# Mask products on four row tiles, logits on two column tiles, and half of the softmax sums on GpSimd

## The chip, the cores and the metric

One core of one Trainium2 chip runs the whole program. The metric is the device time of an execution in microseconds. Lower is better.

## The reference, cut to what matters

Four layers over x of 2 x 1024 tokens with 256 features, each added to x. The change touches the first two.

```python
# 1: cross attention, 16 heads of 16, 77 context keys, masked
Q = norm(x) @ Wq.T + bq;  K = ctx @ Wk.T + bk;  V = ctx @ Wv.T + bv
scores = where(attn_mask, -inf, (Q @ K.T) / sqrt(16))      # per head, 1024 x 77
x = x + softmax(scores) @ V @ Wo.T + bo
# 2: experts with a choice inside groups of 16 tokens
grouped = norm(x).reshape(..., groups, 16, 256)
logits = einsum('btd,des->btes', grouped, controller) + tie       # 64 expert slots
perm = (logits == max(logits over the 16 tokens))                 # one token per slot
sel = einsum('btd,btes->besd', grouped, perm)
x = x + einsum('besd,btes->btd', relu(sel @ f1 + bias) @ f2, perm)
# 3: x = x + norm(x) @ W1.T + constants of ctx;  4: x = x + int8 linear of norm(x)
```

The mask used is the same for every query: it tells which of the 77 keys are valid, given as 2 x 1024 x 77 bytes.

## The kernel before

The tokens are 16 tiles of 128, T = 0 to 15, in 8 units u of two tiles. Five engines run their own fixed lists of steps, written out by hand at the end of each engine's block, and meet at semaphores. Nothing reorders them at run time: a step that waits holds every step behind it on its engine.

Up to the experts the steps of a unit are these. `turn_block`, `project` (TensorE) transpose the normalized x and make Q. `scores(T)` writes the 16 heads x 77 keys of a tile into four PSUM banks (pS4), four heads a bank: first the mask product (line 1361), which lays minus 2^100 on masked keys by one bf16 product of 77 keys by 308 columns for each bank, then eight products on four tiles of 32 rows (line 1365). VectorE takes the maximum (`peaks`, L903), subtracts it into SBUF (`shift`, L914); ScalarE exponentiates (L557); TensorE transposes the weights in three groups (`turn_weights`, L1376) and ScalarE copies them (L531). VectorE sums the weights of each head (`totals`, L922) and inverts (`invert`, L928); GpSimd spreads the inverses (`full_inverses`, L411). `values(u)` (L1401) runs on four tiles of 32 columns; `weigh`, `output` (L1415) and `residual` end the attention.

Routing: statistics (L855, L858) and root (GpSimd, L378, L380), `normalize_routing` (L867), `turn_routing`, `logits(u)` (L1437: two products of 256 tokens by 128 columns, the 64 slots twice over), `bias_logits` (L980), `best` (L987), `choose` (L998), `turn_permutation`, `permutation` (ScalarE). The token values are split in a high part (ScalarE, L585) and a low part (GpSimd, L402), and `gather(T)` (L1465) picks the tokens on two tiles of 64 rows. A fp32 product is two matmuls in the trace.

PSUM has eight banks. The four of pS4 serve the scores, one the values, and three work banks go round through `work_order`, a list of all items in the order in which they take a bank. Gathers of tiles from LATE on use the banks of the scores once these are done. SyncE issues nearly all loads in a fixed order; the experts' weights f1 go over the attention's buffers when `values(7)` is done, f2 when `output(7)` is.

## Time and profile before

| | us |
|---|---|
| median of 3 runs (236.18 to 239.08) | 237.78 |
| the profiled execution | 236.99 |
| its span, first to last instruction | 235.2 |
| TensorE / VectorE / ScalarE / GpSimd busy | 220.3 / 193.3 / 134.9 / 81.4 |

A busy TensorE is the union of its matmuls, which overlap. Its granted clock was 0.993 of full speed over the span. The experts' first product starts at 138.21 us. In the order of time the span has a start of loads and projections, a long stretch in which the 16 score blocks and all that hangs on them alternate (scores(4) begins at 34.44 us, values(7) at 118.68), a tail up to the experts, and the rest.

### The profile page before, as it was taken

The page shows a single profiled execution, that of the slowest core. Times are in us where ns is not written, and L with a number is a line of the kernel's source. Part 1 is how long each engine was busy: PE and PEld are TensorE (multiplying, and loading weights), DVE is VectorE, ACT ScalarE, POOL GpSimd, SP SyncE. Part 2 cuts the span into 40 slices and gives each one's busy share as a digit, 9 for nine tenths or more (in the row PEclk, how much of TensorE's full clock was granted, in tenths as well). Part 3 has the DMA queues.
Part 4 walks back from the last instruction along what each step waited for, and adds up shares of the span by engine and source line. Part 5 has one row for each costly group of instructions (what it writes and reads, how often), then busy time and mean ns, then how long its engine had stood idle before and what let it go on. Part 6 is the DMA issues. An engine that isn't in the chain of part 4 may idle for free.

```text
span 235.2 us, 5850 instructions
## 1 busy us (share of the span) xinstructions
PE 220.3 (94%) x2212; PEld 175.4 (75%) x2212; DVE 193.3 (82%) x392; ACT 134.9 (57%) x246; POOL 81.4 (35%) x115
## 2 busy tenths in 40 slices
PE   8699989999999999999999879999899999995894
PEld 6577767878787677777767679999767677784693
DVE  3699999999899999999968933288457899899694
ACT  2245676555577659586846952378865546432280
POOL 2141134720160505123543400020226859889200
PEclk9999999999999999999999999999999999999799
DMA  7990000000000000000029993010000000000037
GB/s 209 256 323 23 1 0 3 3 1 3 0 3 0 4 0 3 0 1 3 1 63 371 424 419 159 3 47 3 0 3 0 4 1 0 3 0 0 0 119 242
DMA packets 10208, 15.87 MB, mean 67 GB/s; under 512 B 1809, under 2 KB 8645, under 8 KB 9669
## 3 DMA queue, kind: packets, MB, share of 16 engines
q1 hardware_dynamic: 9277, 14.70, 18.0%
q10 hardware_dynamic: 904, 0.80, 1.1%
q8 instruction: 18, 0.29, 0.5%
q14 instruction: 9, 0.07, 0.1%
HBM read 13.40 MB, written 2.10 MB: 66 GB/s over the span
## 4 chain that ended last, share of the span: by engine, by line
PE 73%; DVE 13%; issue 5%; ACT 3%; DMA 3%; POOL 1%; SPq 1%; DVEq 0%; ACTq 0%
PE pW L1401 6%; PE pS L1714 6%; PE pS L1683 6%; PE pS L1376 5%; PE pS L1701 5%; PE pS L1365 4%; PE pS L1343 4%; PE pS L1725 3%; PE pS L1852 3%; PE pW L1415 3%; PE pS L1361 3%; PE pW L1746 3%; DVE arena L867 3%; PE pS L1465 3%; PE pS L1415 3%
## 5 line engine op out<-in xcount | busy, mean ns | idle before, releaser
L531 ACT COPY arena<-pS 128x512 f32<-128x512 f32 (+1 forms) x45 | 23.6, 543 | 14.9 <-PE pS L1376 10.8
L855 DVE BATCH_NORM_STATS2 st<-xres 128x6 f32<-128x256 f32 x64 | 23.9, 415 | 5.6 <-DMA xres<-in_x 4.9
L867 DVE TENSOR_SCALAR arena<-xres,mv,rstd 128x256 f32<-128x256 f32 x64 | 23.8, 416 | 2.1 <-POOL rstd L380 1.4
L378 POOL TENSOR_SCALAR var<-mv 128x2 f32<-128x2 f32 x32 | 7.6, 237 | 52.1 <-DVE mv L858 52.1
L778 ACT COPY arena<-pS 128x512 f32<-128x512 f32 x32 | 17.3, 592 | 13.5 <-PE pS L1714 13.0
L380 POOL TENSOR_TENSOR rstd<-var,mhalf 128x2 f32<-128x2 f32 x32 | 24.0, 749 | 2.7
L903 DVE TENSOR_REDUCE mx<-pS 128x16 f32<-128x1232 f32 x16 | 22.9, 1432 | 0.4 <-PE pS L1365 0.3
L914 DVE TENSOR_TENSOR arena<-pS,mx 128x1232 f32<-128x1232 f32 x16 | 22.8, 1427 | 0.3
L922 DVE TENSOR_REDUCE sm<-arena 128x16 f32<-128x1232 f32 x16 | 22.8, 1429 | 0.1
L557 ACT ACTIVATE arena<-arena 128x1232 f32<-128x1232 f32 x16 | 19.8, 1239 | 4.7 <-DVE arena L914 4.7
L531 ACT COPY arena<-pW 128x512 f32<-128x512 f32 (+1 forms) x27 | 14.5, 537 | 9.1 <-PE pW L1386 3.1
L411 POOL COPY arena<-rinv 128x512 f32<-128x512 f32 x8 | 4.9, 612 | 39.5 <-DVE rinv L928 39.5
L1714 PE MATMUL pS<-cst,sel 128*128 128x128 f32 x128 | 17.3, 277 | 0.9 <-DVE sel L1196 0.9
L1714 PEld LDWEIGHTS pS<-cst,sel 128*128 128x128 f32 x128 | 14.2, 141 | 5.3 <-issue 3.7
L531 ACT COPY sel<-pS 128x512 f32<-128x512 f32 x21 | 11.9, 592 | 7.1 <-PE pS L1465 7.0
L1746 PE MATMUL pW<-w_s,arena 128*128 128x256 f32 x64 | 15.4, 384 | 0.2 <-ACT arena L784 0.2
L1401 PE MATMUL pW<-arena 128*32 128x256 f32 x256 | 15.5, 382 | 0.2 <-issue 0.2
L1376 PE MATMUL pS<-cst,arena 128*128 128x128 f32 x101 | 15.5, 279 | 0.0
L1343 PE MATMUL pS<-arena 128*128 128x256 f32 x56 | 13.5, 383 | 1.8 <-ACT arena L531 1.8
L1683 PE MATMUL pS<-sel,arena 128*64 128x128 f32 x256 | 14.2, 273 | 1.0 <-DVE sel L971 1.0
L1683 PEld LDWEIGHTS pS<-sel,arena 128*64 128x64 f32 x256 | 14.0, 137 | 1.2 <-issue 1.2
L1191 DVE TENSOR_SCALAR arena<-pS,fb_s 128x128 f32<-128x128 f32 x16 | 4.5, 344 | 11.1 <-PE pS L1683 11.1
(133 smaller groups left out, 505.7 us busy)
## 6 DMA issues: line engine op xcount, KB each, us to landing
arena<-in_f SPq DMA_DIRECT2D x8, 512.0 KB, 7.7
arena<-in_f SPq DMA_DIRECT2D x4, 1024.0 KB, 16.0
out<-xres SPq DMA_DIRECT2D x8, 256.0 KB, 2.2
xres<-in_x SPq DMA_DIRECT2D x7, 256.0 KB, 7.8
xres<-in_x SPq DMA_DIRECT2D x2, 128.0 KB, 2.4
sel<-in_WkT ACTq DMA_DIRECT2D x1, 256.0 KB, 3.3
arena<-in_WqT ACTq DMA_DIRECT2D x1, 256.0 KB, 5.7
sel<-in_WvT SPq DMA_DIRECT2D x1, 256.0 KB
```

The costliest lines, as they stand in the source:

```text
L380: g.tensor_tensor(rstd[:, n, 0:tiles], var[:, n, 0:tiles], mhalf[:, 0:tiles], ALU.pow).then_inc(done, 1)
L531: a.copy(dst, src(wb[k])).then_inc(work_out[k], 1)
L855: own.did(v.bn_stats(st6[:, n, t, :], xres[:, T + t, :]))
L867: ins = v.tensor_scalar(dst(t), xres[:, T + t, :], mv[:, n, t, 0:1], rstd[:, n, t:t + 1], ALU.subtract, ALU.mult)
L903: own.did(v.tensor_reduce(by_head(mx[:, T % 2, :]), heads(pS4[:, :, 0:BK]), X, ALU.max))
L914: v.tensor_tensor(probability(T), heads(pS4[:, :, 0:BK]), by_head(mx[:, T % 2, :]).unsqueeze(3).to_broadcast([P, JR, HB, NK]), ALU.subtrac ...
L922: own.did(v.tensor_reduce(by_head(sm[:, T % 4, :]), probability(T), X, ALU.add))
L1343: ins = mm(wb[k][:, o * Q:(o + 1) * Q], wq_s[:, c, o * P:(o + 1) * P], xnT[:, u % 2, c, :], start=(c == 0), stop=(c == C - 1))
L1376: ins = tp(wb[k][:, i * P:(i + 1) * P], prob[:, T % 2, c * P:(c + 1) * P], ident)
L1401: ins = mm(pAV[32 * j:32 * j + 32, o * Q:(o + 1) * Q], vb[:, u // UB, (2 * j + o) * 2 + n, :], probT[:, u % 2, chunk_at(j, o, n), :], star ...
L1683: ins = mm(banks[u % 4][h * F:(h + 1) * F, i * P:(i + 1) * P], f1_s[:, c, e, :], selT[:, c, e, :], start=(c == 0), stop=(c == C - 1))
L1714: ins = tp(tb[k][:, n * D + c * P:n * D + (c + 1) * P], interT[:, c, g0:g0 + 2, :].rearrange("p g e -> p (g e)"), ident)
```

## The change

The 77 keys are cut in groups of 26, 26 and 25. The host lays each group of the mask out four times, at partitions 0, 32, 64 and 96, and `scores` runs for each group one product for each of the four banks, on the row tile of 32 that the bank's partition offset selects, over 4 heads x 26 keys. The mask is 128 partitions x 3 groups x 2048 bytes in place of 77 x 2048; it is loaded in two transfers, and ScalarE casts it in five pieces. `logits` runs the 64 slots once: the even and the odd groups of 16 tokens go to the lower and upper 64 partitions of the output, as products of 128 columns on two column tiles. The addition of tie and the maximum behind it thus have 128 elements a partition in place of 256. `totals` is split: GpSimd's new `fold` adds keys 38 to 75 to keys 0 to 37 and copies key 76; VectorE sums the 39 values. `shift(T)` now also waits for the fold of T - 2. LATE goes from 8 to 4. All lists of steps up to the experts, and `work_order`, are written in a new order; of them the diff shows one line.

```diff
+HK = (NK + 1) // 2
+KEYS = ((0, 26), (26, 52), (52, NK))
+KS = 26
...
 GT = 16
-LATE = 8
+MASKED = (0, 2, 4, 8, 12)
+LATE = 4
...
-        mask_s = take(NB * SQ // 2).bitcast(BF16)
-        neg_b = take(BK // 2).bitcast(BF16)
+        neg_b = take(HB * KS // 2).bitcast(BF16)
+        rfull = take(2 * 2 * D).rearrange("p (r t d) -> p r t d", r=2, t=2)
...
-        lg = take(2 * Q).rearrange("p (r q) -> p r q", r=2)
-        rfull = take(2 * 2 * D).rearrange("p (r t d) -> p r t d", r=2, t=2)
+        lg = take(2 * P).rearrange("p (r q) -> p r q", r=2)
+        folded = take(2 * H * HK).rearrange("p (r h k) -> p r h k", r=2, h=H)
+        mask_s = take(len(KEYS) * NB * SQ // 2).bitcast(BF16).rearrange("p (m q) -> p m q", m=len(KEYS))
...
-            ("xT", 0), ("q", 0), ("xT", 1), ("xT", 2), ("q", 1), ("pt", 0, 0), ("q", 2), ("pt", 0, 1),
...
+            ("xT", 0), ("q", 0), ("xT", 1), ("q", 1), ("xT", 2), ("pt", 0, 2), ("pt", 0, 1), ("pt", 0, 0),
...
-            sp.dma_start(mask_w[0:NK, :].rearrange("k (b q) -> k b q", b=NB),
-                         maskT.rearrange("b k q -> k b q")).then_inc(mask_in, 16)
+            sp.dma_start(mask_w[:, :, 0:P], maskT[:, :, 0:P]).then_inc(mask_in, 16)
...
-            for k in range(2, NU):
+            for k in range(2, 5):
+                sp.dma_start(unit(k), x_u[k]).then_inc(x_in[k], 16)
+            sp.dma_start(mask_w[:, :, P:], maskT[:, :, P:]).then_inc(masks_in, 16)
+            for k in range(5, NU):
                 sp.dma_start(unit(k), x_u[k]).then_inc(x_in[k], 16)
...
-            for h in range(2):
-                sp.dma_start(ctrl_s[:, :, h * ES:(h + 1) * ES], ctrl.rearrange(chunks, c=C)).then_inc(rest_in, 16)
+            sp.dma_start(ctrl_s[:, :, :], ctrl.rearrange(chunks, c=C)).then_inc(rest_in, 16)
...
+            def fold(T):
+
+                pool.wait_ge(exp_ok, T + 1)
+                after(pool, tot_ok, T - 1)
+                p = prob[:, T % 2, :].rearrange("p (j n) -> p j n", j=JR)[:, :, 0:BK].rearrange("p j (h k) -> p j h k", h=HB)
+                half = folded[:, T % 2, :, :].rearrange("p (j h) k -> p j h k", j=JR)
+                g.tensor_copy(half[:, :, :, HK - 1], p[:, :, :, NK - 1]).then_inc(fold_ok, 1)
+                g.tensor_tensor(half[:, :, :, 0:HK - 1], p[:, :, :, 0:HK - 1], p[:, :, :, HK - 1:NK - 1],
+                                ALU.add).then_inc(fold_ok, 1)
...
-                act.wait_ge(sm_in, 16)
-                a.activation(neg_b[0:NK, :], rep_s[0:NK, 0:BK], ACT.Copy, scale=-BIG).then_inc(neg_ok, 1)
+                act.wait_ge(a_in, 16)
+                a.activation(heads(neg_b), diag.unsqueeze(1).to_broadcast([P, HB, KS]), ACT.Copy, scale=-BIG).then_inc(neg_ok, 1)
...
-                act.wait_ge(mask_in, 16)
-                a.copy(mask_s[0:NK, first:end], mask_u[0:NK, first:end]).then_inc(mask_ok, 1)
+                act.wait_ge(mask_in if end <= 4 * P else masks_in, 16)
+                a.copy(mask_s[:, :, first:end], mask_u[:, :, first:end]).then_inc(mask_ok, 1)
...
+                    dve.wait_ge(fold_ok, 2 * (T - 1))
...
-                dve.wait_ge(exp_ok, T + 1)
+                dve.wait_ge(fold_ok, 2 * T + 2)
                 after(dve, rinv_ok, T // 2 - 1)
-                own.did(v.tensor_reduce(by_head(sm[:, T % 4, :]), probability(T), X, ALU.add))
+                v.tensor_reduce(sm[:, T % 4, :], folded[:, T % 2, :, :], X, ALU.add).then_inc(tot_ok, 1)
 
             def invert(u):
 
-                own.settle()
+                dve.wait_ge(tot_ok, 2 * u + 2)
                 after(dve, rfull_ok, u - 1)
...
-                v.tensor_tensor(groups(lg[:, u % 2, :]), groups(wb[k][:, 0:Q]),
-                                tie_s[:, :].unsqueeze(1).to_broadcast([P, GU, GT]), ALU.add).then_inc(work_out[k], 1)
+                v.tensor_tensor(groups(lg[:, u % 2, :]), groups(wb[k][:, 0:P]),
+                                tie_s[:, :].unsqueeze(1).to_broadcast([P, GU // 2, GT]), ALU.add).then_inc(work_out[k], 1)
...
-                if T in (0, 2):
-                    pe.wait_ge(mask_ok, T // 2 + 1)
+                if T in MASKED:
+                    pe.wait_ge(mask_ok, MASKED.index(T) + 1)
                 after(pe, sub_ok, T)
-                for j in range(JR):
-                    mm(pS4[:, j, 0:BK], mask_s[0:NK, T * P:(T + 1) * P], neg_b[0:NK, :], start=True, stop=False, skip_group_check=True)
+                for m, (k, end) in enumerate(KEYS):
+                    for j in range(JR):
+                        rows = slice(32 * j, 32 * j + end - k)
+                        mm(heads(pS4[:, j, 0:BK])[:, :, k:end], mask_s[rows, m, T * P:(T + 1) * P],
+                           heads(neg_b[rows, :])[:, :, 0:end - k], start=(m == 0), stop=False, skip_group_check=True)
...
-                    ins = mm(wb[k][:, 0:Q], ctrl_s[:, c, :], xn2T[:, u % 2, c, :], start=(c == 0), stop=(c == C - 1))
+                    for h in range(2):
+                        ins = mm(wb[k][h * ES:(h + 1) * ES, 0:P], ctrl_s[:, c, :],
+                                 xn2T[:, u % 2, c, :].rearrange("p (n h t) -> p h n t", h=2, t=GT)[:, h],
+                                 start=(c == 0), stop=(c == C - 1), skip_group_check=True)
```

The lists before and now, at three places. VectorE, from `peaks(1)` to `shift(3)` before (L903 is peaks, L914 shift, L922 totals, L867 a normalization, L855 and L858 statistics, L928 invert):

```order
L903 TENSOR_REDUCE mx<-pS 128x16
L914 TENSOR_TENSOR arena<-pS,mx 128x4x308
L855 BN_STATS st<-xres 128x6 x2
L858 BN_AGGR mv<-st 128x2 x2
L922 TENSOR_REDUCE sm<-arena 128x16
L903 TENSOR_REDUCE mx<-pS 128x16
L914 TENSOR_TENSOR arena<-pS,mx 128x4x308
L867 TENSOR_SCALAR arena<-xres,mv,rstd 128x256 x2
L922 TENSOR_REDUCE sm<-arena 128x16
L903 TENSOR_REDUCE mx<-pS 128x16
L928 RECIPROCAL rinv<-sm 128x2x4x2x2
L914 TENSOR_TENSOR arena<-pS,mx 128x4x308
```

Now, from `peaks(1)` to `shift(3)` (L942 peaks, L954 shift, L962 totals, L906 a normalization):

```order
L942 TENSOR_REDUCE mx<-pS 128x16
L954 TENSOR_TENSOR arena<-pS,mx 128x4x308
L906 TENSOR_SCALAR arena<-xres,mv,rstd 128x256 x2
L962 TENSOR_REDUCE sm<-arena 128x16
L942 TENSOR_REDUCE mx<-pS 128x16
L954 TENSOR_TENSOR arena<-pS,mx 128x4x308
L962 TENSOR_REDUCE sm<-arena 128x16
L906 TENSOR_SCALAR arena<-xres,mv,rstd 128x256 x2
L942 TENSOR_REDUCE mx<-pS 128x16
L954 TENSOR_TENSOR arena<-pS,mx 128x4x308
```

Before this stretch the list before has the normalizations of units 3 and 4, now neither; with them here, unit 5's normalization and statistics and `invert(0)` have gone behind `shift(3)`.

TensorE around a call of logits before (L1386 inverses, L1426 and L1437 routing and logits(2), L1361 mask, L1365 scores(12) and (13)):

```order
L1376 MATMUL pS<-cst,arena 128x128 x3
L1376 MATMUL pW<-cst,arena 128x128 x3
L1386 MATMUL pS<-cst,arena 128x128 x4
L1426 MATMUL pS<-cst,arena 128x128 x4
L1376 MATMUL pW<-cst,arena 128x128 x4
L1376 MATMUL pS<-cst,arena 128x128 x3
L1437 MATMUL pS<-arena,ctrl_s 128x256 x2
L1386 MATMUL pW<-cst,arena 128x128 x4
L1361 MATMUL pS<-arena 128x308 x4
L1365 MATMUL pS<-arena 128x154 x8
```

Now, around `logits(2)` and `logits(3)` (L1469 routing, L1481 logits, L1403 mask, L1408 scores(15)):

```order
L1469 MATMUL pS<-cst,arena 128x128 x4
L1481 MATMUL pS<-arena,ctrl_s 64x128 x4
L1419 MATMUL pW<-cst,arena 128x128 x4
L1481 MATMUL pS<-arena,ctrl_s 64x128 x4
L1403 MATMUL pS<-arena 128x4x26 x8
L1403 MATMUL pS<-arena 128x4x25 x4
L1408 MATMUL pS<-arena 128x154 x8
```

Logits are products of 64 partitions by 128; a mask block is 8 + 4 products; routing and logits of two units stand together.

GpSimd before (L392 adds a bias, L411 spreads inverses, L378 and L380 root, L417 a cast):

```order
L392 TENSOR_TENSOR xres<-xres,arena 128x512 x2
L411 COPY arena<-rinv 128x512
L392 TENSOR_TENSOR xres<-xres,arena 128x512 x2
L378 TENSOR_SCALAR var<-mv 128x2
L380 TENSOR_TENSOR rstd<-var,mhalf 128x2
L417 CAST w_s<-sel 128x512
L378 TENSOR_SCALAR var<-mv 128x2
```

Now (L402 bias, L421 and L422 the fold, L431 inverses, L388 and L390 root):

```order
L421 COPY arena<-arena 128x16
L422 TENSOR_TENSOR arena<-arena 128x16x38
L431 COPY arena<-rinv 128x512
L421 COPY arena<-arena 128x16
L422 TENSOR_TENSOR arena<-arena 128x16x38
L402 TENSOR_TENSOR xres<-xres,arena 128x512
L388 TENSOR_SCALAR var<-mv 128x2
L390 TENSOR_TENSOR rstd<-var,mhalf 128x2
L402 TENSOR_TENSOR xres<-xres,arena 128x512
L421 COPY arena<-arena 128x16
L422 TENSOR_TENSOR arena<-arena 128x16x38
```

Folds stand between all other steps of GpSimd, and wait behind them.

## Rows read from the trace of the kernel before

**Rows 1.** Windows: stretch, length, busy us of each engine (instructions), clock, DMA share, GB/s
```profile
20.00:34.00 14.00, 13.32 (x126) 10.87 (x124) 13.86 (x19) 8.90 (x17) 1.86 (x4) 1.00 0.00 1
34.44:118.68 84.24, 84.02 (x833) 63.53 (x833) 81.18 (x123) 56.25 (x102) 28.11 (x37) 1.00 0.01 2
118.68:138.21 19.53, 17.25 (x154) 12.63 (x153) 15.54 (x40) 14.38 (x29) 6.95 (x8) 1.00 0.84 322
138.20:235.20 97.00, 88.80 (x992) 75.28 (x992) 68.76 (x173) 48.21 (x89) 38.14 (x50) 0.98 0.13 48
```

**Rows 2.** Timeline of VectorE, start to scores(4): start us, us, instruction
```profile
24.02 0.74 DVE L855 BATCH_NORM_STATS2 st<-xres 128x6 f32<-128x256 f32 x2
...
25.01 1.44 DVE L922 TENSOR_REDUCE sm<-arena 128x16 f32<-128x1232 f32 x1
...
29.19 0.73 DVE L867 TENSOR_SCALAR arena<-xres,mv,rstd 128x256 f32<-128x256 f32 x2
29.83 1.43 DVE L922 TENSOR_REDUCE sm<-arena 128x16 f32<-128x1232 f32 x1
...
32.64 0.35 DVE L928 RECIPROCAL rinv<-sm 128x32 f32<-128x32 f32 x1
32.91 1.38 DVE L914 TENSOR_TENSOR arena<-pS,mx 128x1232 f32<-128x1232 f32 x1
```

**Rows 3.** Chain that ended last: start us, us, what; end of tail, first experts
```profile
132.11 1.30 POOL xl L402
...
138.21 14.20 PE pS L1683 x256
```

**Rows 4.** Timeline of TensorE's matmuls, two score blocks' surroundings
```profile
47.23 0.93 PE L1376 MATMUL pS<-cst,arena 128*128 128x128 f32 x7
48.09 1.93 PE L1401 MATMUL pW<-arena 128*32 128x256 f32 x32
...
51.10 0.69 PE L1361 MATMUL pS<-arena 77*128 77x308 bf16 x4
51.72 0.81 PE L1365 MATMUL pS<-arena 32*128 32x154 f32 x16
52.46 2.00 PE L1415 MATMUL pW<-arena 128*128 128x256 f32 x8
54.29 1.89 PE L1343 MATMUL pS<-arena 128*128 128x256 f32 x8
56.03 0.38 PE L1478 MATMUL pS<-sel 128*128 128x256 f32 x1
```

**Rows 5.** One line's instructions: durations ns min/median/max, L1361's weight loads
```profile
L1361 PEld LDWEIGHTS pS<-arena x64: 95/97/100, 12.8 to 106.4; 77*128 77x128 bf16 x64
```

**Rows 6.** Timeline of TensorE around logits(0)
```profile
60.69 1.03 PE L1437 MATMUL pS<-arena,ctrl_s 128*128 128x256 f32 x4
61.56 0.60 PE L1376 MATMUL pS<-cst,arena 128*128 128x128 f32 x4
```

**Rows 7.** Groups by line and shape: count, busy us, mean ns, idle before
```profile
L922 DVE TENSOR_REDUCE sm<-arena 128x16 f32<-128x1232 f32 x16 | 22.8, 1429 | 0.1
L557 ACT ACTIVATE arena<-arena 128x1232 f32<-128x1232 f32 x16 | 19.8, 1239 | 4.7 <-DVE arena L914 4.7
...
L402 POOL TENSOR_TENSOR xl<-arena,xh 128x512 fp32r<-128x512 f32 x8 | 10.2, 1277 | 8.6 <-ACT xh L585 8.6
...
L411 POOL COPY arena<-rinv 128x512 f32<-128x512 f32 x8 | 4.9, 612 | 39.5 <-DVE rinv L928 39.5
...
L987 DVE TENSOR_REDUCE gmax<-arena 128x16 f32<-128x256 f32 x8 | 3.3, 412 | 0.1
```

**Rows 8.** Timelines of GpSimd and of VectorE near 217 us
```profile
216.65 1.27 POOL L488 TENSOR_TENSOR xres<-xres,arena 128x512 f32<-128x512 f32 x1
...
217.12 1.26 DVE L867 TENSOR_SCALAR arena<-xres,mv,rstd 128x256 f32<-128x256 f32 x2
```

**Rows 9.** Waits of GpSimd: total us, times, longest
```profile
POOL xl L402 <- ACT xh L585: 8.6, 4, 3.6
```

More of the change, by code:

```diff
@@ L1132, in _ @@
             choose(2)
[L1133 to L1148 removed]
             best(3)
             shift(15)
+            invert(6)
+            bias_logits(4)
```

552 lines of the change are left out of this document (289 added, 263 removed), and 24 rows, old and new, of the table work_order.

## The prediction

> **What bounds the kernel now.** I cut the span at the first expert product, because the change leaves everything behind it as it was: from 138.2 us on the engines do the same work in the same order [rows 1], so 97.0 of the 235.2 us cannot move. Then I read the windows ahead of it. Between 34.44 and 118.68 us TensorE is busy for 84.02 of 84.24 us and VectorE for 81.18; ScalarE has 56 and GpSimd 28 [rows 1]. So TensorE's order of work is the clock there, and VectorE is 3% from being it. Ahead of 34 us the two are just as close (13.32 and 13.86 of 14 us), but the releaser is VectorE: scores(4), the first product of the gapless part, needs the end of shift(3), and the row of that shift ends at 34.29 [rows 2]. Behind 118.68 TensorE has 2.3 us of gaps in 19.5: this is a chain of short handings-over from output(7) through statistics, normalization, two casts and a GpSimd subtraction to the last gathers [rows 3].
>
> **The change part by part.**
>
> *Mask product.* Before, four bf16 products of 308 columns take from 51.10 to 51.72, the drain ahead of the 32-row tiles included: 0.13 us each, 0.52 us in all, and 0.10 of drain [rows 4]. Now each score block has 12 products of 104 or 100 columns, four at a time on four row tiles. At the same 0.42 ns a column a round of four is 0.044 us of columns. How fast tiled bf16 rounds follow each other no row shows. Nearest is the score product itself: 16 matmuls of 154 fp32 columns on the same tiles in 0.74 us (51.72 to 52.46), where one after another they would need 16 x 0.13 = 2.1 us; so the four do run side by side [rows 4]. Lower bound, three rounds at their columns: 0.13 us. Upper bound, every matmul at the mean of that block, 0.74 / 16 = 0.046: 12 x 0.046 = 0.55. I take a round at 0.055, a little over its columns, since the weight load of 0.097 us [rows 5] can run beside the round ahead: 0.17 us, and 0.05 for the first, exposed load. Saved: 0.52 - 0.22 = **0.30 us a block**, bounds -0.08 and +0.39. The blocks 4 to 15 lie in the gapless part: 12 x 0.30 = -3.6 us; those before it are in the term of the start.
>
> The Trainium skill (TensorEngine Tiling, "Instruction Overhead") says that each matmul costs about 60 cycles however short it is. By that page 12 matmuls are 12 x 25 ns = 0.30 us, a block saves 0.17 and not 0.30 us, and the sum below would come out 1.6 us higher; no row here has matmuls short enough to decide it.
>
> *Logits.* Before, four recorded matmuls of 256 columns fill 60.69 to 61.56, 0.87 us [rows 6]. Now eight of 128 columns, two at a time on two column tiles. The expert products have that form: 256 in 14.20 us, 0.055 each [rows 3], so 8 x 0.055 = 0.44. Saved: 0.43 us a call. Four calls come ahead of values(7) on TensorE in both orders: -1.7 us. VectorE's addition and maximum behind each fall to half the elements, about 0.13 us each by the slope below.
>
> *Switches of tiling.* Each time the array goes from one tiling to another the order pays. A transpose costs 0.109 in an unbroken run (four in 0.60, less the 0.27 that one lasts, over three) [rows 6]. Seven ahead of the 32-column tiles take 0.86 us (47.23 to 48.09) instead of 0.76: 0.10 of drain. The output product behind a tiled block takes 1.83 us (52.46 to 54.29), the next one of the same size 1.74: 0.09 of exposed weight load [rows 4]. A switch is 0.1 to 0.2, I take 0.17. Counted through TensorE's order, there were 64 switches ahead of the experts and there are 78 now, since logits no longer run on the whole array: 8 more up to values(7) (+1.4 us) and 6 behind it (+1.0). The column tiles thus give back most of what they win.
>
> *Sums of weights.* VectorE's totals read 1232 elements in 1.43 us; a reduction of 256 takes 0.41 [rows 7], 1.04 ns an element. Over the 624 folded ones: 0.80, so -0.63 us x 16 = -10.1 us of VectorE. Added on GpSimd: a copy of 16 and an addition of 608 elements. An addition of 512 takes 1.27, so 1.3 to 1.5 us, and the copy 0.1 to 0.2, well under the 0.61 of a 512-element one [rows 7]; together 1.7 us x 16 = 27 us on an engine that works 28 of the 84 us [rows 1]. That is hidden as long as the sum arrives before VectorE asks for it. The invert behind waits for totals as before.
>
> *Start.* VectorE's work ahead of the end of shift(3) loses two halves of totals (2 x 0.63), a pair of statistics with its aggregation (24.02 to 25.01: 0.99), one normalization pair (29.19 to 29.83: 0.64) and a reciprocal (32.64 to 32.91: 0.27) [rows 2]: **-3.2 us**. TensorE must keep up: it loses two blocks of transposes (2 x 0.44), three mask blocks' savings, gains a pair of 0.33 and had 0.7 us of gaps in 20 to 34 us [rows 1], some 2.1 to 2.5 us, with as much again of gaps ahead of that. It just follows. Scores(4) then starts near 31.3. The two blocks come back behind it: +0.87 - 0.33 = +0.5.
>
> *Moved across values(7).* One gather goes behind it (-0.67), a turn of inverses and one logits call go ahead (+0.44 +0.44): +0.2.
>
> *Mask bits and their transfer.* ScalarE now casts 6144 elements a partition where it cast 2048, some 4 us more at the 1.0 ns an element of its exponent [rows 7], on an engine with 28 us to spare in the gapless part [rows 1]; hidden. The mask is 0.6 MB more, most of it queued behind the fifth pair of x tiles; every later load is needed after 30 us. Hidden. If the cover went, the first 0.2 MB would hold up the first projection by under 1 us, and scores(0) has about 2 us before VectorE's peaks(0).
>
> *Tail.* TensorE's own work there loses three logits savings (1.3) and what moved ahead (0.9), gains the gather (0.67) and six switches (1.0); the chain passes through two logits calls and their VectorE work. I take **-0.7**; bounds -2 and +0.5.
>
> **Sum:** -3.2 -3.6 -1.7 +1.4 +0.5 +0.2 -0.7 = -7.1 us. The profiled execution took 236.99 us (span 235.2), 0.8 less than the median of the runs shown, 237.78. So 229.9 for such an execution and **230.7 us** for the median. What is late next: TensorE still. Its work in the middle falls by about 3 us, VectorE's by 12 x 0.63 less the 1.6 that moved in, about 6.
>
> **Rivals.**
>
> *Small tiled matmuls gain nothing* (the change does not do what it says). For it: nothing in the trace shows bf16 rounds under 0.1 us, and the weight load of 0.097 us is longer than a round's columns [rows 5]. Against it: the fp32 blocks show both loads and matmuls side by side. At 0.55 us a block the 12 blocks give +0.8 (with the 0.05) instead of -3.6, so 235.1; at a load a round (0.29) it is 232.2.
>
> *GpSimd and VectorE stand in each other's way.* The row at 217.12 is a pair of normalizations that takes 1.26 us in place of 0.64, and the first of them ends only after the GpSimd addition that began at 216.65 is over [rows 8]. Ahead of 138 us this happens in no row, but 16 additions of 1.4 us among 16 pairs will meet. If half of the 12 later pairs lose 0.7 us each, VectorE gets 4 us back of the 6 that it won, is again 3% from TensorE, and queued peaks hold up scores: I price it at 2 us, so 232.7. The Trainium skill (SBUF, "Who interferes with whom") has the rule: a VectorE operation in a 2-port mode and a GpSimd instruction lock each other out for a whole instruction, and the first to issue wins. The pair at 217.12 agrees (0.94 us for a 0.41 us instruction, in the trace).
>
> *Slower: the folds come late.* GpSimd works in order. Two of its instructions wait for others, full_inverses for VectorE's reciprocal and low_part for ScalarE's cast, the latter 8.6 us in four waits, up to 3.6 [rows 9]; it cost nothing, as nobody was waiting. Now a fold stands behind them, totals wait for the fold, and peaks of the next block stand behind totals in VectorE's order, so a late fold stops scores and with it TensorE. The point from which it decides: exponent 1.24 [rows 7] and fold 1.7 us end 3.0 us after a shift; the new order leaves 2.8 (totals(0)) to 7 us. A wait of 0.8 us more than that in each of 12 blocks is +9.6, so 240.3; at 1.2 us 245. Against it: most places leave 4 us and more, and GpSimd is half idle.
>
> *More than the sum*: VectorE's slack also closes small gaps and the tail follows by 2 us: 227.5 to 228.5.
>
> **How the numbers follow.** Forecast case (228.5 to 232.5) 0.50; no gain from the mask tiles (to 235.2) 0.16; port conflicts (232 to 235) 0.12; more than the sum 0.08; folds late 0.07 (over 240); and 0.07 for two of the losses at once, 235.4 to 240. The range 227.5 to 235.0 leaves out the last two and the edges. One per cent is 2.4 us, about what these runs can tell from no change: under 235.4 lie 0.50 + 0.16 + 0.12 + 0.08 = 0.86, less 0.03 for the edge of the mask rival, 0.83; within one per cent 0.11; slower 0.06.
>
> **What the changed profile would show.** Right: scores(4) near 31.3 us; a mask block of 12 in 0.2 to 0.3 us before its score block of 16; eight logits matmuls in 0.44 with about 0.1 of gap on either side; totals at 0.80 and folds at 1.3 to 1.5 us; first expert product near 131; TensorE still over 98% busy in between. Wrong: mask blocks of 0.5 us; normalization rows of 0.9 us and more beside GpSimd additions; VectorE idle ahead of totals with GpSimd as its releaser, and idle TensorE with it. What would upset the sum most is a start that does not move, if TensorE and not VectorE paces it, and a tail whose chain has grown by the fold ahead of the last inverse.

## The result, and the profile after

| | before | changed |
|---|---|---|
| median, us | 236.98 (4 runs, 235.94 to 239.08) | 227.24 (4 runs, 226.93 to 228.12) |
| the profiled execution / its span | 236.99 / 235.2 | 226.93 / 225.1 |
| scores(4) starts | 34.44 | 32.19 |
| values(7) starts | 118.68 | 110.25 |
| first expert product | 138.21 | 128.41 |
| from there to the end of the span | 96.98 | 96.7 |
| VectorE / GpSimd busy | 193.3 / 81.4 | 181.1 / 104.8 |

The ratio is 0.9594, interval [0.9556, 0.9632]. Two later series of the same kernel gave 227.42 and 226.80 us, ratios 0.9565 and 0.9569. Executions more than 1.5% above the fastest of their kernel count in the medians but in no ratio. The change gains 9.7 us; 7.1 were forecast, and the time lies 0.3 us under the lower end of the range.

The windows of the changed kernel, the last three cut at the marks of [rows 1] (stretch, length, busy us of TensorE, its weight loads, VectorE, ScalarE, GpSimd, then clock, DMA share and GB/s):

```profile
12.00:32.19 20.19, 18.92 (x209) 16.59 (x208) 19.04 (x31) 11.57 (x20) 9.64 (x14) 0.92 0.40 127
32.19:110.25 78.06, 77.97 (x953) 60.17 (x953) 73.69 (x134) 59.31 (x106) 47.72 (x65) 1.00 0.01 2
110.25:128.41 18.16, 15.83 (x166) 11.23 (x165) 13.74 (x36) 14.38 (x30) 6.98 (x8) 1.00 0.84 326
128.41:225.10 96.69, 88.56 (x992) 75.14 (x992) 68.73 (x173) 48.17 (x89) 38.15 (x50) 0.98 0.14 52
```

Against [rows 1] the middle stretch is 6.2 us shorter (84.24 to 78.06), the tail 1.4 (19.53 to 18.16) and scores(4) starts 2.25 us earlier. TensorE is as "gapless" as before (77.97 of 78.06), VectorE has 4.4 us to spare, GpSimd went from 28 to 48 us.

TensorE's matmuls around scores(8) and logits (start us, us, tile, shape, count), which answer to [rows 4] and [rows 6]:

```profile
59.75 0.49 PE L1419 MATMUL pW<-cst,arena 128*128 128x128 f32 x3
60.17 0.32 PE L1403 MATMUL pS<-arena 26*128 26x104 bf16 x12
60.33 0.76 PE L1408 MATMUL pS<-arena 32*128 32x154 f32 x16
61.01 0.99 PE L1419 MATMUL pS<-cst,arena 128*128 128x128 f32 x7
...
71.70 0.60 PE L1419 MATMUL pS<-cst,arena 128*128 128x128 f32 x4
72.23 0.66 PE L1481 MATMUL pS<-arena,ctrl_s 128*64 128x128 f32 x8
72.82 0.55 PE L1419 MATMUL pW<-cst,arena 128*128 128x128 f32 x3
73.29 0.32 PE L1403 MATMUL pS<-arena 26*128 26x104 bf16 x12
```

Twelve mask products take 0.16 us, start to start (60.17 to 60.33), where the four of before took 0.62; the score block behind them 0.68 instead of 0.74. The three transposes ahead take 0.42 (59.75 to 60.17) and not 3 x 0.109 = 0.33: the other 0.09 is the wait for the full array to run empty before the tiled products begin (the drain), which before lay inside the mask block. A logits call takes 0.59 (72.23 to 72.82), not 0.87, with 0.09 more of drain ahead.

Groups by line and shape (count, busy us, mean ns, idle before and its releasers), which answer to [rows 7]:

```profile
L422 POOL TENSOR_TENSOR arena<-arena 128x608 f32<-128x608 f32 x16 | 20.5, 1278 | 0.0
L962 DVE TENSOR_REDUCE sm<-arena 128x16 f32<-128x624 f32 x16 | 12.7, 793 | 0.4 <-DVE cb L1078 0.2 <-issue 0.2
L421 POOL COPY arena<-arena 128x16 f32<-128x16 f32 x16 | 3.6, 222 | 26.5 <-ACT arena L593 26.4
L1027 DVE TENSOR_REDUCE gmax<-arena 128x8 f32<-128x128 f32 x8 | 2.2, 281 | 0.1
```

Totals take 0.79 us, and what they wait for is 0.4 us in all and never GpSimd (L421 and L422 are missing from their releasers). A fold costs 0.22 + 1.28 = 1.5 us.

The chain that ended last in the tail, against [rows 3]: the same handings-over, 9.8 us earlier.

```profile
122.31 1.29 POOL xl L412
128.41 14.19 PE pS L1729 x256
```

### The profile page after: what moved, and what is told of

It is laid out like the page before. It is cut to its first block, busy times and chain, and to the rows that moved or that the text cites. A ratio compares the mean times of both kernels' runs of the same rounds, so it can differ in the third digit from the quotient of the medians.

```text
span 225.1 us, 6221 instructions
## 1 busy us (share of the span) xinstructions
PE 211.4 (94%) x2372; PEld 170.9 (76%) x2372; DVE 181.1 (80%) x392; ACT 137.8 (61%) x249; POOL 104.8 (47%) x147
## 4 chain that ended last, share of the span: by engine, by line
PE 78%; DVE 11%; issue 3%; DMA 3%; SPq 2%; ACT 2%; POOL 1%; DVEq 0%; ACTq 0%
PE pW L1444 7%; PE pS L1760 6%; PE pS L1729 6%; PE pS L1419 6%; PE pS L1747 5%; PE pS L1458 5%; PE pS L1408 4%; PE pS L1771 4%; PE pS L1898 4%; PE pS L1383 3%; PE pW L1792 3%; PE pW L1419 3%; PE pS L1511 3%; DMA xres<-in_x 3%; DVE st L894 3%
## 5 line engine op out<-in xcount | busy, mean ns | idle before, releaser
L567 ACT COPY arena<-pS 128x512 f32<-128x512 f32 (+1 forms) x46 | 24.3, 540 | 8.8 <-PE pS L1419 3.8
L390 POOL TENSOR_TENSOR rstd<-var,mhalf 128x2 f32<-128x2 f32 x32 | 24.1, 752 | 2.7
L906 DVE TENSOR_SCALAR arena<-xres,mv,rstd 128x256 f32<-128x256 f32 x64 | 23.8, 416 | 1.9 <-POOL rstd L390 1.4
L942 DVE TENSOR_REDUCE mx<-pS 128x16 f32<-128x1232 f32 x16 | 22.9, 1431 | 1.0 <-PE pS L1408 0.7
L954 DVE TENSOR_TENSOR arena<-pS,mx 128x1232 f32<-128x1232 f32 x16 | 22.8, 1427 | 0.3
L422 POOL TENSOR_TENSOR arena<-arena 128x608 f32<-128x608 f32 x16 | 20.5, 1278 | 0.0
L388 POOL TENSOR_SCALAR var<-mv 128x2 f32<-128x2 f32 x32 | 8.1, 253 | 25.4 <-DVE mv L897 25.3
L1419 PE MATMUL pS<-cst,arena 128*128 128x128 f32 x106 | 17.2, 281 | 0.0
L421 POOL COPY arena<-arena 128x16 f32<-128x16 f32 x16 | 3.6, 222 | 26.5 <-ACT arena L593 26.4
L1419 PEld LDWEIGHTS pS<-cst,arena 128*128 128x128 f32 x106 | 12.1, 143 | 3.7 <-issue 3.0
L412 POOL TENSOR_TENSOR xl<-arena,xh 128x512 fp32r<-128x512 f32 x8 | 10.2, 1279 | 9.8 <-ACT xh L621 9.7
L567 ACT COPY sel<-pS 128x512 f32<-128x512 f32 x22 | 12.6, 597 | 2.2 <-PE pS L1511 2.0
```

Source lines behind the costliest of these rows:

```text
L390: g.tensor_tensor(rstd[:, n, 0:tiles], var[:, n, 0:tiles], mhalf[:, 0:tiles], ALU.pow).then_inc(done, 1)
L422: g.tensor_tensor(half[:, :, :, 0:HK - 1], p[:, :, :, 0:HK - 1], p[:, :, :, HK - 1:NK - 1], ALU.add).then_inc(fold_ok, 1)
L567: a.copy(dst, src(wb[k])).then_inc(work_out[k], 1)
L906: ins = v.tensor_scalar(dst(t), xres[:, T + t, :], mv[:, n, t, 0:1], rstd[:, n, t:t + 1], ALU.subtract, ALU.mult)
L942: own.did(v.tensor_reduce(by_head(mx[:, T % 2, :]), bank_heads(pS4[:, :, 0:BK]), X, ALU.max))
L954: v.tensor_tensor(probability(T), bank_heads(pS4[:, :, 0:BK]), by_head(mx[:, T % 2, :]).unsqueeze(3).to_broadcast([P, JR, HB, NK]), ALU.su ...
```

## The experiments

Every kernel computes the full result. Each ratio is to the executions of the kernel before in the same series, whose median was 236.46 to 237.55 us. "Work" and "waits" below come from the start-to-start paces of TensorE's matmuls between scores(4) and values(7): a group's work is its count by the pace it has in an unbroken run, switches of tiling at their smallest price, and what the stretch has beyond is wait. The split depends on which pace is taken as the unbroken one: worked out a second time, from the lowest time between the starts of a group and of the next for each kind of group, before had 81.2 / 3.0 and the changed kernel 76.3 / 1.8. Differences between kernels are thus good to some 0.7 us, the single numbers less.

| kernel | median us | ratio to before, interval | scores(4) | stretch to values(7) | its work / waits |
|---|---|---|---|---|---|
| before | 236.98 | | 34.44 | 84.24 | 81.7 / 2.6 |
| changed | 227.24 | 0.9594 [0.9556, 0.9632] | 32.19 | 78.06 | 77.4 / 0.7 |
| x_nofold | 233.99 | 0.9871 [0.9817, 0.9925] | 33.62 | 84.36 | 77.4 / 7.0 |
| x_oldmask | 232.69 | 0.9800 [0.9758, 0.9841] | 32.42 | 83.61 | 82.6 / 1.0 |
| x_oldlogits | 229.22 | 0.9660 [0.9600, 0.9721] | 31.36 | 79.39 | 78.5 / 0.9 |
| x_oldorder | 233.57 | 0.9807 [0.9737, 0.9878] | 34.59 | 81.65 | 76.1 / 5.6 |
| x_onlyorder | 236.77 | 0.9997 [0.9965, 1.0029] | 32.77 | 85.75 | |
| b_mask | 234.36 | 0.9919 [0.9890, 0.9949] | 34.27 | 81.64 | 76.8 / 4.9 |
| b_fold | 236.03 | 0.9982 [0.9953, 1.0011] | 33.19 | 84.42 | 81.7 / 2.7 |
| b_logits | 235.10 | 0.9941 [0.9917, 0.9965] | 34.11 | 83.55 | 81.1 / 2.5 |
| x_slowfold | 227.36 | 0.9614 [0.9574, 0.9654] | 31.80 | 79.92 | |
| x_maskrow | 226.23 | 0.9536 [0.9481, 0.9591] | 31.36 | 78.24 | |

### One part taken out

x_nofold: totals whole on VectorE, no fold.

```diff
-                dve.wait_ge(fold_ok, 2 * T + 2)
+                dve.wait_ge(exp_ok, T + 1)
...
-                v.tensor_reduce(sm[:, T % 4, :], folded[:, T % 2, :, :], X, ALU.add).then_inc(tot_ok, 1)
+                own.did(v.tensor_reduce(by_head(sm[:, T % 4, :]), probability(T), X, ALU.add))
```

> The changed kernel with all its orders, but the sums of the weights whole on VectorE again, as before; GpSimd adds nothing. Theory W (TensorE's work and hidden waits; VectorE has to stay under it): VectorE's 73.7 us of the 78.1 us stretch from scores(4) to values(7) grow by 12 x 0.63 to 81.3, so VectorE paces it: 3.2 us and some waits more there, 1 us in the start: 232 us (230.5 to 234). Rival V (the fold is incidental, TensorE's shorter work and the order made the gain): 227 to 228.5.

Measured 233.99. TensorE's work is the changed kernel's and the stretch 6.3 us longer: VectorE has become the bound.

```profile
33.62:117.98 84.36, 79.24 (x954) 60.26 (x954) 83.04 (x133) 59.15 (x104) 28.57 (x37) 1.00 0.01 2
```

VectorE 83.04 of 84.36, TensorE 79.24. Without the fold, nothing of what TensorE saves in the stretch can be had. Of the 3.1 us between its profiled execution and the one of before, 0.8 come from the start, 1.4 from the tail and 1.0 from the part behind, where the clock did not fall this time (below). The 83.04 are not work alone. 81.3 were expected, and the other 1.75 are two instructions that ran beside a GpSimd addition: a normalization of 1.20 us in place of 0.41 (the first of the pair below) and one `choose` of 1.24 in place of 0.29, at 108.1. A third, a normalization of 1.01, lies in the start. None of the changed kernel's instructions ahead of the experts is long in this way, so the price of 6.6 us for the fold holds some of it. VectorE's row, and GpSimd's:

```profile
73.11 1.52 DVE L880 TENSOR_SCALAR arena<-xres,mv,rstd 128x256 f32<-128x256 f32 x2
71.63 2.52 POOL L402 TENSOR_TENSOR xres<-xres,arena 128x512 f32<-128x512 f32 x2
```

x_oldmask: the old mask product, its one transfer and its layout.

```diff
-                for m, (k, end) in enumerate(KEYS):
...
+                for j in range(JR):
+                    mm(pS4[:, j, 0:BK], mask_s[0:NK, T * P:(T + 1) * P], neg_b[0:NK, :], start=True, stop=False, skip_group_check=True)
```

> The changed kernel, but the mask product of before: four products of 77 keys by 308 columns on the whole array, and the small mask transfer. Theory W: a block is 0.52 us more of columns, less 0.15 of tiled rounds, with the entry to the tiles moved: 0.40 each, 12 blocks in the stretch and a little in the start: 232.4 us (231.5 to 233.5). Rival P (a block saves the predicted 0.30 and the rest of the gain is waits): 230.9 to 231.3. By the rule of a fixed cost for each matmul (0.17 a block) 229.5.

Measured 232.69. The stretch's work grows by 5.2 us in 12 blocks, 0.43 a block, where the prediction had 0.30; W holds.

x_oldlogits: 256 tokens a product on the whole array, and VectorE's 256 elements.

```diff
-                    for h in range(2):
-                        ins = mm(wb[k][h * ES:(h + 1) * ES, 0:P], ctrl_s[:, c, :],
...
+                    ins = mm(wb[k][:, 0:Q], ctrl_s[:, c, :], xn2T[:, u % 2, c, :], start=(c == 0), stop=(c == C - 1))
```

> The changed kernel, but logits as before: two products of 256 tokens on the whole array with the slots twice over, and VectorE's 256-wide additions and maxima. Theory W: a call is 0.87 us in place of 0.44 plus two switches of tiling (0.15 each where both neighbours are on the whole array): 0.13 to 0.28 more, eight calls, so 228.5 us (227.8 to 229.3). Rival L (column tiles are worth the full 0.43 a call): 230.5.

Measured 229.22: by the ratios the logits are worth 1.6 us. The profiled executions are 1.8 us apart: 1.3 in the stretch (1.1 of it TensorE's work), 1.05 in the tail (19.21 against 18.16) and 0.3 from the experts on, less 0.8 that the start came earlier for another reason (below).

### The orders

x_oldorder: all three mechanisms in the lists of before, LATE 8. The folds, which have no place there, go where GpSimd's list leaves room.

```diff
-LATE = 4
+LATE = 8
...
-            ("xT", 0), ("q", 0), ("xT", 1), ("q", 1), ("xT", 2), ("pt", 0, 2), ("pt", 0, 1), ("pt", 0, 0),
+            ("xT", 0), ("q", 0), ("xT", 1), ("xT", 2), ("q", 1), ("pt", 0, 0), ("q", 2), ("pt", 0, 1),
```

> All three new mechanisms in the orders of before (folds put into GpSimd's list where the exponents end in the trace of before; LATE 8). Theory W: mask 12 x 0.40, logits about 1, half of totals(0) and (1) in the start 1.3, some waits closed: 230.5 us (229.5 to 231.5), so the orders themselves are worth some 3 us. Rival O (the orders carry most of the gain): 233 or more. Rival N (the orders are worth nothing): 227.3.

Measured 233.57, outside theory W's range and inside rival O's: the orders are worth 5 us, not 3. They do not save TensorE work. On the contrary, its work in the stretch is 76.1 us with the old lists and 77.4 with the new; but its waits are 5.6 against 0.7, and scores(4) comes 2.4 us later. Two things go wrong here that the changed kernel's trace does not show. First, a fold is late. VectorE's waits (what waited, for what: total us, times, longest):

```profile
DVE sm L963 <- POOL arena L423: 2.4, 2, 1.3
```

Two of sixteen totals (L963) stand 1.2 us each for the addition (L423): the "folds late" rival at two places. Second, the rival of VectorE and GpSimd in each other's way: three normalizations beside a fold's addition take 0.89, 1.50 and 1.23 us in place of 0.41 (at 58.9, 65.3 and 85.3 us), and two `choose` instructions 0.55 and 0.86 in place of 0.29, 3.2 us of VectorE in all. How much of the 5 us each of the two costs no run separates.

x_onlyorder: the new lists with none of the mechanisms.

> The changed kernel's orders and LATE 4 with none of its three mechanisms: the mask product, its one transfer and its layout as before (the casts stay five), logits on the whole array with 256 tokens, totals whole on VectorE and no fold. Question: do the orders carry a gain of their own (they were worth about 5 us in the comparison with the old orders around all three mechanisms)? Theory A, the prices add up: taking out the fold alone cost 6.6 us, the old mask 4.9, the old logits 1.6; all three together 13.1 us, 240.3 us, slower than the kernel before. Theory M, the busier engine decides, not the sum: without the fold VectorE's list bounds the stretch from scores(4) to values(7) at 84.4 us, with the old mask TensorE's work bounds it at 83.6; together about 84.4 plus four logits' longer VectorE work (1.0 us), 85.5; with a start at 33.8, a tail of 19.3 and the rest 97 and 1.8 that is 237.4 (236 to 239), the same as before. Theory O, the orders gain by themselves: 232 to 234.

Measured 236.77, ratio 0.9997: theory M, also in its parts (stretch 85.75 for 85.5, tail 19.22 for 19.3). The window:

```profile
32.77:118.52 85.75, 85.08 (x838) 64.28 (x838) 83.86 (x133) 57.77 (x105) 28.64 (x38) 1.00 0.01 2
```

So the new orders are worth 5 us around the three mechanisms, and without them nothing that can be told from zero. Prices found by taking parts out (by the ratios 6.6, 4.9 and 1.6) do not add up. In a stretch where two engines are nearly level the busier one decides, and where neither fills it (x_oldorder: TensorE's work 76.1, VectorE busy 73.4 of 81.65 us) the handings-over in the lists do.

### One part alone in the kernel before

b_mask, b_fold and b_logits add one mechanism to the kernel before, in its own lists.

> The kernel before with the new mask product alone (its transfer and five casts included), all orders of before. Theory W: TensorE's work falls by 12 x 0.40 in the stretch from scores(4) to values(7), but VectorE's 81.2 us of it stay: of the 84.2 us at most 3 can go before VectorE paces it, so 234.3 us (233.3 to 235.3). Rival P (TensorE alone counts): 232.2.

> The kernel before with the fold alone: VectorE loses 10.1 us of totals, TensorE's work is as it was. Theory W: the start, paced by VectorE, falls by half of totals(0) and (1), 1.3 us, and of the 2.6 us of waits between TensorE's matmuls up to 2 go: 234.5 us (233.5 to 235.7). Rival G (TensorE was never waiting in the stretch, as its busy share of 99.7% says): 235.7 or more. Rival C (folds and VectorE's normalizations block each other, or late folds): 237 or more.

> The kernel before with the new logits alone. Theory W: TensorE 0.13 less a call and VectorE 0.27: 235.8 us (235 to 236.6), at the edge of what can be told. Rival L (0.43 a call): 233.7.

Measured 234.36, 236.03 and 235.10 beside 236.80. b_mask's work falls by 4.9 us and its time by 1.9 (by the ratio): the waits grow from 2.6 to 4.9 us, with VectorE busy for 80.3 of the 81.6 us; W had 234.3. b_fold takes 6 us off VectorE and gains nothing that can be told from zero, as G had it:

```profile
33.19:117.61 84.42, 84.19 (x832) 63.43 (x832) 74.73 (x123) 56.72 (x103) 46.64 (x63) 1.00 0.01 2
```

VectorE 74.7 (81.2 before), TensorE 84.2 of 84.4 still. G's reason, that TensorE never waits there, does not hold: the waits are 2.7 us, as before. VectorE's load is not their source. In before, ten groups of products in the stretch start 0.14 to 0.15 us behind the end of a ScalarE copy (L531) and 1.2 us later in all than such groups at their lowest pace. One of them, the logits at 104.77, behind the copy that ends at 103.46 + 1.17 = 104.63 (TensorE, then ScalarE):

```profile
104.22 0.49 PE L1376 MATMUL pS<-cst,arena 128*128 128x128 f32 x3
104.77 1.10 PE L1437 MATMUL pS<-arena,ctrl_s 128*128 128x256 f32 x4
103.46 1.17 ACT L531 COPY arena<-pS 128x512 f32<-128x512 f32 x2
```

The three transposes have 0.55 us there and need 0.33 in an unbroken run. b_fold has the same ten places and the same 1.2 us; the changed kernel has four, with 0.3.

C is right in a part that the total hides. Beside folds three normalizations take 0.90, 1.50 and 0.83 us in place of 0.41 and one `choose` 0.81 in place of 0.29, 2.5 us too much together. VectorE's pair, and the fold beside it:

```profile
64.46 1.82 DVE L895 TENSOR_SCALAR arena<-xres,mv,rstd 128x256 f32<-128x256 f32 x2 [0.38 <-POOL rstd L382]
64.54 1.27 POOL L414 TENSOR_TENSOR arena<-arena 128x608 f32<-128x608 f32 x1
```

By the ratios the three give 1.9 + 0.4 (not told from zero) + 1.4 = 3.7 us one by one, 4.6 together in the old lists, and 9.6 with the new.

### How much room the folds have

x_slowfold: each addition is done twice, the first time into a spare buffer.

```diff
+                for out in (spare.rearrange("p (j h) k -> p j h k", j=JR), half):
+                    g.tensor_tensor(out[:, :, :, 0:HK - 1], p[:, :, :, 0:HK - 1], p[:, :, :, HK - 1:NK - 1],
+                                    ALU.add).then_inc(fold_ok, 1)
```

> The changed kernel with GpSimd's addition of the fold done twice, the first time into a spare buffer, so each fold takes 2.8 us in place of 1.5 and GpSimd has 20.5 us more work beside VectorE. In the trace of the changed kernel the folds end between 0.44 and 5.7 us ahead of their totals; five of the sixteen have less than 1.3 us (0.44, 0.99, 1.02, 1.05, 1.24). Theory W, only the late ones cost: VectorE waits 0.8 + 0.3 + 0.3 + 0.2 + 0.0 = 1.7 us for folds in all, somewhat more where two folds stand together, and half of it or more is taken up by VectorE's own spare time (it is busy 73.7 of 78.1 us): 227.5 to 229.5, forecast 228.4; the totals' waits name GpSimd. Theory N, the fold has room for twice its length: 227.2. Theory C, GpSimd's work beside VectorE costs VectorE something in itself (a shared port): VectorE's own instructions become longer, more than 231.

Measured 227.36, by its ratio 227.8: between W and N. Of the five places only one became late, for 1.4 us:

```profile
L965 DVE TENSOR_REDUCE sm<-arena 128x16 f32<-128x624 f32 x16 | 12.7, 794 | 1.7 <-POOL arena L425 1.4 <-DVE cb L1081 0.2
```

Its window:

```profile
31.80:111.72 79.92, 78.31 (x953) 60.36 (x953) 75.02 (x134) 59.67 (x105) 63.99 (x78) 1.00 0.01 2
```

The stretch is 1.9 us longer (79.92 against 78.06). Its median hides part of that, because three of its four executions had the full clock (1.000), and no execution of the changed kernel did. C falls by its number (more than 231) but not as a mechanism: with GpSimd at 64 of 80 us, three of VectorE's normalizations in the first 128 us took 0.56 to 0.63 us in place of 0.41, and two `choose` (L1041) 1.00 and 0.69 in place of 0.29, 1.6 us together. In the changed kernel none did; its only long normalization is 0.94 us, at 207 us, the answer to [rows 8].

### What makes twelve products short

x_maskrow exchanges the two loops around the mask products, so that three on one row tile follow each other.

```diff
-                for m, (k, end) in enumerate(KEYS):
-                    for j in range(JR):
+                for j in range(JR):
+                    for m, (k, end) in enumerate(KEYS):
```

> The changed kernel with the two loops around the mask products exchanged: the three products of one row tile follow each other, then the next tile's three, where the changed kernel goes round the four tiles. The same 12 products, the same numbers. In the changed kernel the 12 take 0.153 us from the first to the first score product. Theory W, the rotation is what lets them overlap: three products on one tile follow each other at their own columns (0.044 us each), the next tile's can begin only when issued behind them, so a block takes 0.045 x 2 x 4 or more, 0.4 to 0.55 us, 0.25 to 0.4 us a block more in 16 blocks: 230.5 to 233.5, forecast 231.5. Theory Q, the tiles have their own queues deep enough to take the products as they come and the loop order is free: a block stays at 0.15 to 0.2 and the time at 227.2 (226.5 to 228).

From the first product to the first score product it is 0.153 us in both orders, 13 ns a product in the mean, and W falls. The loop order is all but free: the score block behind takes 0.71 us in place of 0.69, and the stretch 78.24 in place of 78.06. The time, 226.23, was lower than Q allows. x_maskrow2 is the same kernel beside the changed kernel, a_again:

> The changed kernel itself, once more. Its first four executions (226.93 to 228.12 us) had a granted TensorE clock of 0.982 to 0.990 over the span; executions of kernels with the same order of TensorE, with the mask loops exchanged (x_maskrow) or with a few products more at the start (x_warm), had 0.992 to 1.0 and took 225.2 to 226.5. Theory K, where the clock falls is chance: a longer series of this kernel shows some executions at 0.99 and above with 225.3 to 226.3 us, its ratio comes to 0.954 to 0.958, and the difference to x_maskrow vanishes (under 0.5 us). Theory L, the changed kernel falls at its own place (a TensorE standstill of 1.2 us ahead of scores(1)) every time: the clock stays at 0.98 to 0.99 and the median at 227 or more.

> The kernel with the two mask loops exchanged, once more, on the same chip as the changed kernel. Theory K (the clock's falls are chance, the loop order is free): the median within 0.5 us of the changed kernel's in this call. Theory M, the loop order itself gives something: at least 0.8 us less than the changed kernel's.

Measured 227.42, ratio 0.9565 [0.9515, 0.9615], and 227.09, ratio 0.9553 [0.9508, 0.9598]: no difference, so M falls. But a_again's clock was never above 0.985, as L said.

### The clock at the start

In the changed kernel TensorE stands still ahead of scores(1), and the clock falls to half, 1.2 of 2.4 GHz, right behind. TensorE's timeline, a window with its clock, and VectorE's timeline:

```profile
8.60 1.99 PE L1383 MATMUL pS<-arena 128*128 128x256 f32 x8 [0.76 <-ACT arena L567]
...
15.36 1.90 PE L1552 MATMUL pW<-sel 77*128 77x64 f32 x16
18.46 0.45 PE L1403 MATMUL pS<-arena 26*128 26x104 bf16 x12 [1.21 <-DVE arena L954]
18.70 1.37 PE L1408 MATMUL pS<-arena 32*128 32x154 f32 x16
```

```profile
16.90:22.50 5.60, 4.39 (x47) 3.95 (x45) 5.29 (x9) 1.94 (x3) 2.68 (x5) 0.70 0.49 138
```

```profile
20.22 1.44 DVE L942 TENSOR_REDUCE mx<-pS 128x16 f32<-128x1232 f32 x1 [0.21 <-PE pS L1408]
...
24.95 1.44 DVE L942 TENSOR_REDUCE mx<-pS 128x16 f32<-128x1232 f32 x1 [0.46 <-PE pS L1408]
```

The score block takes 1.37 us instead of 0.76, and peaks(1) and peaks(2) wait 0.67 us for scores. The same stretch in x_maskrow2:

```profile
9.78 1.99 PE L1384 MATMUL pS<-arena 128*128 128x256 f32 x8 [1.75 <-ACT arena L568]
...
16.56 1.90 PE L1553 MATMUL pW<-sel 77*128 77x64 f32 x16
18.41 0.35 PE L1404 MATMUL pS<-arena 26*128 26x104 bf16 x12
```

```profile
16.90:22.50 5.60, 5.42 (x68) 5.03 (x67) 5.52 (x8) 4.14 (x6) 2.19 (x4) 1.00 0.48 136
```

The first projection began at 9.78 instead of 8.60 us; TensorE's list reached scores(1) 1.2 us later and did not stand still, and scores(4) came at 31.28, the 31.3 forecast. a_again has the projection at 8.79, a standstill of 1.36 and a fall at 18.8. That the earlier projection leads to the later scores(4), by way of the standstill and the fall, is argued from these and not shown: x_oldlogits has the projection at 9.22 and scores(4) at 31.36, a_third 9.18 and 33.10. Between those two it is the fall that differs: none ahead of scores(4) in the first, one at 24.3 in the second, and VectorE stands idle for 1.45 us ahead of peaks(3). What makes the first projection early or late (the query weights arrive while all loads run) wasn't tried.

x_warm, x_warm2: eleven bf16 products of 256 columns into a free bank ahead of scores(1). x_warm3: fourteen more ahead of the first projection. a_third is the changed kernel beside the last two.

```diff
+            warm_gap(11)
             scores(1)
```

> The changed kernel with 11 products of 256 bf16 columns on zeros in TensorE's gap ahead of scores(1). In the trace TensorE stands still for 1.4 us there and its granted clock is then half for 3.4 us (18.49 to 21.91), in which a score block takes 1.3 us in place of 0.69 and VectorE waits 0.7 us ahead of peaks(1) and peaks(2). Theory K (that stay at half clock is what the start fell short by): clock 1.0 there, scores(4) 0.7 to 0.9 us earlier, 226.5 us. Rival S (VectorE's own work paces the start in any case): no change, 227.2.

> The changed kernel, a third time, as the neighbour of x_warm2 and x_warm3 on one chip. Its first ten executions show a clock of 0.968 to 0.990 and never more; both profiled ones have TensorE standing still for 1.21 and 1.36 us ahead of scores(1) and the clock at half right behind (18.5, 18.8 us). Theory L (the fall belongs to this standstill and comes nearly always): again under 0.991, 227.0 to 227.6. Theory K (chance): as many executions at 0.991 and above as x_warm has.

> The changed kernel with eleven bf16 products of 256 columns in TensorE's gap ahead of scores(1), once more: before, five of six executions had a clock of 0.991 to 1.0 and took 225.95 to 226.45 us, the sixth fell at 11.3 us, behind a wait of 2.06 us ahead of the first projection, and took 228.84. Theory L: the fall at 18.5 us is gone, 226.2, some 1.0 us under a_third in the same call. Theory K: no difference to a_third beyond 0.4 us.

> As x_warm2, with fourteen such products more in the gap ahead of the first projection (7.8 to 8.6 or 9.9 us, depending on when the query weights arrive). Theory L2: both places at the start are covered, no execution falls ahead of 34 us, the clock is 0.991 or 1.0 in every one that is undisturbed, and the time 226.0 with a narrower spread, under a_third by 1.0 to 1.4 us. Rival: where the weights arrive early the fourteen products (1.5 us) push the projection back by up to 0.7 us and with it the start, so 226.5 or more.

| kernel | median us | ratio, interval | clock of its executions |
|---|---|---|---|
| a_third | 226.80 | 0.9569 [0.9530, 0.9608] | 0.983, 0.992 x5 |
| x_warm | 226.19 | 0.9573 [0.9532, 0.9614] | 0.983 to 1.000 |
| x_warm2 | 226.34 | 0.9535 [0.9493, 0.9576] | 0.989 x2, 0.992 x2, 1.000 x2 |
| x_warm3 | 226.27 | 0.9538 [0.9502, 0.9574] | 0.989 to 1.000, three at 1.000 |

Beside a_third x_warm2 and x_warm3 gain 0.5 us and not the 1.0 that L had, and their intervals don't tell it from nothing. L is right in part: a_third, against L, ran mostly at 0.992, but none of the changed kernel's 16 executions reached 1.000, while six of the eighteen with the added products did. The profiled a_third had a standstill of 0.85 us ahead of scores(1) and its fall at 24.3. The profiled x_warm fell at 11.3, behind a wait of 2.06 us ahead of the first projection, and had scores(4) at 33.83. x_warm3 ran the whole start at the full clock and scores(4) came at 32.23 all the same. Its first projection was at 10.05, 0.27 behind x_maskrow2's, so there was no gap ahead of scores(1), and the eleven products stood in the way: TensorE ran them from 18.45 to 19.75, scores(1) began 1.3 us later than in x_maskrow2, and VectorE's peaks(1) waited 1.12 us. What the clock gave was given back there.

## Why the prediction missed, step by step

The direction held, and each of the three mechanisms does what was said of it; the total was 2.6 us short by the medians and 3.0 by the profiled executions (236.99 to 226.93, -10.1 for -7.1). Another 0.8 of the 3.5 us between 230.7 and 227.24 is the reference: its median was 237.78 over the three runs that I had and 236.98 with the fourth. From 237.78 the measured ratio gives 228.1, inside the range; that the time lies below it is in part this accident.

| term | forecast | measured |
|---|---|---|
| start, scores(4) | -3.2 | -2.25 |
| TensorE's work in the stretch (mask -3.6, logits -1.7, switches +1.4, moved +0.7); -4.9 by the second working | -3.2 | -4.3 |
| waits in the stretch (-1.2 by the second working) | 0 | -1.9 |
| tail | -0.7 | -1.4 |
| from the experts on | 0 | -0.2 |

**Mask, mis-sized.** "I take a round at 0.055 ... and 0.05 for the first, exposed load", 0.22 us a block, was 0.153: a round takes 0.047 to 0.057, near its columns, no load is exposed, and the score block behind became 0.05 shorter (0.74 to 0.69), which I had not counted; probably its own first load now lies beside the mask rounds. The drain ahead, 0.10 then and 0.09 now, stays on both sides as forecast. Net 0.40 to 0.43 in place of 0.30, 1.2 to 1.6 us over twelve blocks. By the Trainium skill (TensorEngine Tiling (Array Packing), "Instruction Overhead": "Each matmul has ~60 cycle overhead on TRN2") the estimate was 12 x 25 ns = 0.30 us for the twelve; the trace shows 0.153 and speaks against it for products on different row tiles. The sum that went by the row was the better one.

**Waits taken for nothing: the step that failed.** "TensorE's order of work is the clock there" came from 84.02 busy of 84.24 us. That busy time is a union of matmul records, each 0.27 to 0.38 us long, that follow each other every 0.11 to 0.22. An engine that waits 0.1 us between two of them looks busy. By the start-to-start paces the stretch of before held 2.6 us of waits, of which the changed kernel closed 1.9 (3.0 and 1.2 by the second working). VectorE's 3% from the bound, which the prediction did read, is not where they came from: b_fold took 6 us off VectorE and kept them. In the trace 1.2 us of them stand behind ScalarE's copies of transposed tiles, and 0.3 are left after the change. The new lists alone do not do it either (x_onlyorder, 3.4 us of waits by the second working): there VectorE is busy for 83.86 of 85.75 us, and TensorE stands still for its shift (L928), 0.7 us at two places. It takes the lists for one and the fold for the other. Where the rest of the waits comes from stays open.

**Switches and logits.** Both were priced too high, and most of it cancelled, which is luck: entering a tiling costs 0.09, and a logits call nets 0.15 to 0.22 (0.6 us of work for four calls in b_logits, 1.1 for five in x_oldlogits). The forecast had 1.7 - 1.4 = 0.3 us for the calls ahead of values(7). That the column tiles give back most of what they win was right.

**Start.** VectorE paced it as said and the working (31.3) was met in executions at the full clock (x_maskrow2 31.28, x_oldlogits 31.36, both with the same list for VectorE's start). The profiled one, with a standstill of 1.21 us and the halved clock, was 0.9 later.

**Tail.** It shrank by twice the forecast: TensorE's work by 1.25 (15.77 to 14.52), its waits hardly (3.77 to 3.64). The six switches more there, at 0.09 each, cost 0.5 and not 1.0.

**Folds.** Priced right (1.5 for 1.7, totals 0.79 for 0.80) and hidden. But the sum gave VectorE's -10.1 us a value only at the start; x_nofold shows that 6.6 of the 9.7 us hang on them, some of it on instructions that are long in x_nofold and not in the changed kernel, though alone they are worth 0.4, not told from zero.

**Rivals.** "Mask gains nothing" falls by the 0.153. (Its price has a slip: 12 x 0.08 is +1.0 and not +0.8.) The port conflict shows in no row of the changed kernel ahead of the experts, but it is no empty rival: it lengthens VectorE's instructions by 2.5 us in b_fold, 3.2 in x_oldorder and 1.6 in x_slowfold. That the new lists keep normalizations and folds apart is something the forecast had not seen. Late folds show in x_oldorder at two places and in x_slowfold at one. "More than the sum", at 0.08, is the one that came, a little past its 227.5: small gaps closed and the tail shrank, but b_fold does not bear out that VectorE's slack alone closes them.

## What to carry to other kernels

Where two engines are within a few per cent of each other, price the changes as a maximum over engines and not as a sum over parts: here the parts were worth 3.7 us one by one and 9.6 together with lists written for them. After moving work to GpSimd, look at the longest instance of each of VectorE's instructions and not at the mean: in b_fold one of 1.50 us among sixty-four, most of them of 0.41, is a matter of the lists. Read TensorE's spare time from the paces of its matmuls (start to start against the same group in an unbroken run), never from the busy share. Small products on different row tiles could here be taken at their columns.
